# Second-layer experts: squares added up on VectorE ahead of TensorE's sums, and the split of the weights moved to other engines

### What does this kernel compute?

```python
def _wn(v, g):
    n = jnp.sqrt(jnp.sum(v * v, axis=-1, keepdims=True))
    return v / jnp.maximum(n, EPS) * g[:, None]
...
for i in range(E):                     # E = 8, D = 256, H = 1024
    mask = jnp.any(top_idx == i, axis=1).astype(xf.dtype)[:, None]
    xm = xf * mask
    W1 = _wn(w1_v[i], w1_g[i])
    h = xm @ W1.T + b1[i]
    h = h * jax.nn.sigmoid(h)
    W2 = _wn(w2_v[i], w2_g[i])
    out = out + mask * (h @ W2.T + b2[i])
```

### Which lines change?

At a hand-over the high parts of the next expert's weights (a copy with rounding) move from VectorE to ScalarE, and the low parts (raw minus high) from GpSimd to VectorE. Between the split of the rows and the scaling of the block's result, VectorE now adds up the tiles of squares: the two of the first matrix into one, the eight of the second into one. TensorE then sums over partitions one tile of the first matrix for each of its eight column groups, where there were two, and one tile of the second, where there were eight; it waits for the added squares and not for the squares. The first expert's weights, prepared in an earlier stage, are handled as before.

```diff
@@ -1017,6 +1017,13 @@
     return last
 
 
+def sum_added_squares(pe, keep, sums, ones):
+
+    for t in range(H1T):
+        pe.matmul(sums[:, t:t + 1], keep.square["w1"][:, 0, t * P:(t + 1) * P], ones[:, 0:1], start=True, stop=True)
+    return pe.matmul(sums[:, DIM:2 * DIM], ones[:, :], keep.square["w2"][:, 0, :], start=True, stop=True)
+
+
 def roots_of_sums(act, keep, sums):
 
     act.activation(keep.norm["w1"][:, :], sums[:, 0:H1T], ACT.Sqrt)
@@ -1258,6 +1265,7 @@
         raw_in = m.sem("raw_in")
 
         squared = m.primed("squared")
+        squares_added = m.sem("squares_added")
         high_done = m.primed("high_done")
         low_done = m.primed("low_done")
         summed = m.primed("summed")
@@ -1318,12 +1326,6 @@
             @block.gpsimd
             def _(pool):
 
-                def low_parts(e, n):
-                    pool.wait_ge(high_done, FIRST + e)
-                    pool.nop(nofuse=True)
-                    pool.tensor_tensor(w1[n][1][:, :, :], raw1[:, :, :], w1[n][0][:, :, :].bitcast(F32), ALU.subtract)
-                    pool.tensor_tensor(w2[n][1][:, :, :], raw2[:, :, :], w2[n][0][:, :, :].bitcast(F32), ALU.subtract).then_inc(low_done, 1)
-
                 def gather(j):
                     pool.wait_ge(token_ready, j + 1)
                     if not isinstance(j, int) or j > 0:
@@ -1345,8 +1347,6 @@
                 def expert(e, n, last):
                     begin = first_block(pool, e)
                     one_block(begin)
-                    if not last:
-                        low_parts(e + 1, 1 - n)
                     for_rest(pool, begin, e, one_block)
 
 
@@ -1371,6 +1371,10 @@
                     act.activation(square1[:, :, :], raw1[:, :, :], ACT.Square)
                     act.activation(square2[:, :, :], raw2[:, :, :], ACT.Square).then_inc(squared, 1)
 
+                def high_parts(e, n):
+                    act.activation(w1[n][0][:, :, :], raw1[:, :, :], ACT.Copy)
+                    act.activation(w2[n][0][:, :, :], raw2[:, :, :], ACT.Copy).then_inc(high_done, 1)
+
                 def roots(e, n):
                     act.wait_ge(summed, FIRST + e)
                     act.wait_ge(scale_ready, e)
@@ -1394,6 +1398,7 @@
                     one_block(begin, n)
                     if not last:
                         squares(e + 1)
+                        high_parts(e + 1, 1 - n)
                         roots(e + 1, 1 - n)
                     for_rest(act, begin, e, lambda j: one_block(j, n))
 
@@ -1405,9 +1410,9 @@
             def _(pe):
 
                 def norms(e):
-                    pe.wait_ge(squared, FIRST + e)
+                    pe.wait_ge(squares_added, e)
                     pe.wait_ge(root_done, FIRST + e - 1)
-                    sum_squares(pe, keep, sums, ones).then_inc(summed, 1)
+                    sum_added_squares(pe, keep, sums, ones).then_inc(summed, 1)
 
                 def transpose(j):
                     pe.wait_ge(gathered, (j + 1) * 16 * WB)
@@ -1454,10 +1459,19 @@
             @block.vector
             def _(dve):
 
-                def high_parts(e, n):
-                    dve.wait_ge(raw_in, e * 32)
-                    dve.tensor_copy(w1[n][0][:, :, :], raw1[:, :, :])
-                    dve.tensor_copy(w2[n][0][:, :, :], raw2[:, :, :]).then_inc(high_done, 1)
+                def low_parts(e, n):
+                    dve.wait_ge(high_done, FIRST + e)
+                    dve.tensor_tensor(w1[n][1][:, :, :], raw1[:, :, :], w1[n][0][:, :, :].bitcast(F32), ALU.subtract)
+                    dve.tensor_tensor(w2[n][1][:, :, :], raw2[:, :, :], w2[n][0][:, :, :].bitcast(F32), ALU.subtract).then_inc(low_done, 1)
+
+                def add_squares(e):
+
+                    dve.wait_ge(squared, FIRST + e)
+                    dve.tensor_tensor(square1[:, 0, :], square1[:, 0, :], square1[:, 1, :], ALU.add)
+                    for half in (H1T // 2, H1T // 4):
+                        dve.tensor_tensor(square2[:, 0:half, :], square2[:, 0:half, :], square2[:, half:2 * half, :], ALU.add)
+                        dve.drain()
+                    dve.tensor_tensor(square2[:, 0, :], square2[:, 0, :], square2[:, 1, :], ALU.add).then_inc(squares_added, 1)
 
                 def scales(e, n):
 
@@ -1483,7 +1497,7 @@
                     dve.drain()
                     dve.tensor_tensor(flat[1], turned[:, :], flat[0].bitcast(F32), ALU.subtract).then_inc(rowsT_ready, 1)
 
-                def one_block(e, j, n):
+                def one_block(e, j, n, squares_of=None):
                     dve.wait_ge(down_done, FIRST + j)
                     for p in range(PAIRS):
                         dve.wait_ge(h_ready, FIRST + j * H1T + 2 * p + 2)
@@ -1493,6 +1507,8 @@
                     split_rowsT(j + 1)
                     dve.wait_ge(gathered, (j + 2) * 16 * WB)
                     list_block(j + 2, gather_token).then_inc(token_ready, 1)
+                    if squares_of is not None:
+                        add_squares(squares_of)
                     dve.wait_ge(down_done, FIRST + j + 1)
                     dve.tensor_tensor(product[:, :, :], down[:, :].rearrange("p (s n) -> p s n", s=WB)[:, :, 0:DIM], scale2[n][:, None, :].to_broadcast([P, WB, DIM]), ALU.mult).then_inc(product_ready, 1)
                     dve.wait_ge(added, FIRST_DMA + j * 16 * WB)
@@ -1502,9 +1518,9 @@
 
                 def expert(e, n, last):
                     begin = first_block(dve, e)
-                    one_block(e, begin, n)
+                    one_block(e, begin, n, None if last else e + 1)
                     if not last:
-                        high_parts(e + 1, 1 - n)
+                        low_parts(e + 1, 1 - n)
                         scales(e + 1, 1 - n)
                     for_rest(dve, begin, e, lambda j: one_block(e, j, n))
 
```

### What does the profiler show before the change?

The page is one execution under the profiler, slowest core; times in us unless marked ns, Lnnn a source line. Parts: engine busy times, 40 slices in busy tenths (PEclk is TensorE's granted clock), DMA queues, the critical chain, the costliest instruction groups (busy, mean ns, idle before and its releaser), DMA issues. The chain is left out here.

```text
span 3610.8 us, 45093 instructions
## 1 busy us (share of the span) xinstructions
PE 3001.7 (83%) x14970; PEld 1708.2 (47%) x14971; DVE 2356.1 (65%) x3809; ACT 1367.1 (38%) x1613; POOL 821.7 (23%) x509
## 2 busy tenths in 40 slices
PE   7814899648899894899799899796999999999987
PEld 4513788548899892122222223221444444444443
DVE  4567566455666663876676677683677787776773
ACT  1200333113344441255455455454343443443331
POOL 2300455314444542011011011000211121121210
PEclk9955899768899897699999899998899999999998
DMA  3100444522222224312422321301010111011011
GB/s 121 70 31 0 100 93 93 120 104 74 70 59 58 51 37 80 65 36 26 69 41 25 69 44 22 60 5 50 12 34 7 44 48 42 10 57 56 6 45 59
DMA packets 121861, 189.34 MB, mean 52 GB/s; under 512 B 35453, under 2 KB 85650, under 8 KB 115280
## 3 DMA queue, kind: packets, MB, share of 16 engines
q1 hardware_dynamic: 94960, 152.80, 16.5%
q0 software_dynamic: 26752, 34.64, 5.9%
HBM read 124.65 MB, written 61.08 MB: 51 GB/s over the span
## 5 line engine op out<-in xcount | busy, mean ns | idle before, releaser
L2020 DVE TENSOR_REDUCE main_neg_max_half<-main_test 128x1 f32<-128x512 f32 x1024 | 652.7, 686 | 237.2 <-PE main_test L1843 230.4
L1950 ACT ACTIVATE main_probs<-main_score 128x1024 f32<-128x1024 f32 x512 | 501.7, 1024 | 438.7 <-PE main_score L1858 438.1
L1843 PE MATMUL main_test<-main_k_stack,main_q_stack 96*128 96x512 bf16 x1024 | 388.3, 411 | 114.1 <-DVE main_neg_max_half L2020 73.3
L2549 ACT ACTIVATE packed_probs<-packed_score 128x1024 f32<-128x1024 f32 x256 | 262.7, 1026 | 397.3 <-PE packed_score L2429 394.2
L2668 DVE TENSOR_REDUCE packed_neg_max_half<-packed_test 128x1 f32<-128x512 f32 x512 | 333.1, 686 | 96.2 <-PE packed_test L2410 92.1
L1843 PEld LDWEIGHTS main_test<-main_k_stack,main_q_stack 96*128 96x128 bf16 x1024 | 86.0, 98 | 521.5 <-DVE main_neg_max_half L2020 462.7
L1858 PE MATMUL main_score<-main_q_stack,main_k_stack 98*128 98x512 bf16 x1024 | 314.3, 390 | 19.7 <-ACT main_mod L1934 6.0
L1870 PE MATMUL main_acc<-main_probs,main_v 128*32 128x512 f32 x2048 | 280.0, 616 | 5.9 <-DVE main_context L2012 4.4
L2441 PE MATMUL packed_acc<-packed_probs,packed_v 128*64 128x512 f32 x1024 | 263.4, 622 | 0.0
L2410 PE MATMUL packed_test<-packed_k_a,packed_q_a 128*128 128x512 f32 x512 | 209.2, 451 | 57.5 <-DVE packed_neg_max_half L2668 46.8
L2613 POOL TENSOR_TENSOR packed_q_a<-packed_raw_q,packed_q_a 64x1024 fp32r<-64x1024 f32 x32 | 76.4, 2389 | 663.3 <-DVE packed_k_a L2665 617.1
(11 more groups left out here) (398 smaller groups left out, 6307.8 us busy)
## 6 DMA issues: line engine op xcount, KB each, us to landing
keep_ffn_w_raw<-in_l_w SPq DMA_DIRECT2D x16, 1024.0 KB, 6.0
keep_ffn_w_raw<-in_l_w SPq DMA_DIRECT2D x24, 512.0 KB, 4.5
main_q_stack<-scratch_q_parts SPq DMA_DIRECT2D x48, 256.0 KB, 9.7
main_k_stack<-scratch_k_parts SPq DMA_DIRECT2D x48, 256.0 KB, 19.1
packed_rden<-scratch_rden SPq DMA_DIRECT2D x32, 256.0 KB, 3.5
scratch_q_parts<-main_parts SPq DMA_DIRECT2D x8, 768.0 KB, 3.8
scratch_k_parts<-main_parts SPq DMA_DIRECT2D x8, 768.0 KB, 5.9
scratch_xn<-linattn_xn SPq DMA_DIRECT2D x4, 1024.0 KB, 6.6
```

What stands on the lines that cost most here:

```text
L1843: pe.matmul(take_test()[:, :], q_stack[0:STACK, h, t * P:(t + 1) * P], k_stack[0:STACK, h, chunk_at(chunk)], start=True, stop=True).then_i ...
L1950: act.activation(probs[t % 2][j][:, :], take_unit()[:, :], ACT.Exp).then_inc(unit_used, 1)
L2020: dve.tensor_reduce(neg_max_half[:, x // QC, x % QC:x % QC + 1], take_test()[:, :], AX.X, ALU.max, negate=True).then_inc(test_used, 1)
L2549: act.activation(probs[h % 2][t % RING][:, :], take_unit()[:, :], ACT.Exp).then_inc(unit_used, 1)
```

### How fast was the old version?

| | before |
|---|---|
| time, median of 3 runs | 3614.42 us (3614.17 to 3615.79) |
| the profiled execution: its time, its span | 3612.55 us, 3610.8 us |
| TensorE busy (PE), share of the span | 3001.7 us, 83% |
| VectorE busy (DVE) | 2356.1 us, 65% |
| ScalarE busy (ACT) | 1367.1 us, 38% |
| GpSimd busy (POOL) | 821.7 us, 23% |
| granted TensorE clock, mean | 0.902 of full speed |

### Faster or slower?

The kernel now needs 1.4% less time.

| | before | changed |
|---|---|---|
| time, median | 3614.3 us (4 runs) | 3563.38 us (3558.76 to 3570.22, 4 runs) |
| ratio to before, 95% interval | | 0.9861 [0.9842, 0.9881] |
| span of the profiled execution | 3610.8 us | 3558.4 us |
| GpSimd busy | 821.7 us | 775.0 us |
| ScalarE busy | 1367.1 us | 1392.3 us |

The change makes the kernel 50.9 us faster. Cut at three instructions that all kernels have (VectorE's first scale step of the experts, its first cast of the main attention, TensorE's first product of `packed_probs` into `packed_acc`), the profiled executions say where: the experts of the second layer went from 571.5 to 515.1 us (56.4 us less), while the main attention behind them went from 1180.7 to 1183.0 us, the last stage from 1035.7 to 1036.8 us, and the experts began 0.6 us later. 56.4 - 2.3 - 1.1 - 0.6 = 52.4 us, the difference of the spans.

A forecast was written before the change was run, and what follows sets the result against it. VectorE was taken to set the path to the down products at each hand-over. At 6.6 us saved, six hand-overs give 40 us and the other 4: 44 of 3614, about 3570 us; the range allows a saving of 28 to 58 us.

The forecast's parts named there:

- VectorE's step is held up by GpSimd: At the hand-over read, L1466 lasts 6.39 us until GpSimd's second low part ends; unhindered it would take 0.4 us.
- The prices on VectorE: Work added to VectorE at a hand-over: 3.5 us for adding up squares, 4.9 us for the low parts.
- VectorE stays the path: At the changed hand-over TensorE's up products and transposes end by 1209.5, before the down products at 1212.4; VectorE sets the path.
- the warning that the new wait could cost clock: TensorE might start each next block at half clock: 11 us lost against 6.6 saved, seven times, about 3645 us.
- The sum: Over the seven hand-overs: six give 40 us, the one without such idle time 4; 44 us of 3614 saved.
- the clock of the down products: TensorE's clock may also recover; no size of its own, only allowed for in the range, a saving of 28 to 58 us.

### Why was the prediction right, and where its sum was short?

The forecast was 3570 us, 44 us less than before; measured were 3563.4 us, 50.9 us less. The main cause: before, GpSimd subtracted the low parts of the next expert's weights (two passes of 5.1 us) just when VectorE had to make the scales, and VectorE's small scale step, 8 and 256 elements wide, lasted until GpSimd was done (6.39 us where it takes 0.36); TensorE then stood still for the hidden tiles, 32.8 us in six hand-overs. With the low parts alone moved from GpSimd to VectorE (adds and short sums in both kernels, high parts on VectorE in both) the time fell from 3632.2 to 3581.9 us. With the low parts alone put back on GpSimd in the changed kernel, it took 3628.7 us. With the high and low parts moved and TensorE's sums left long, the kernel took 3563.1 us on one chip and 3572.2 us on another, against 3612.5 and 3613.7 before. With the adds and short sums alone it took 3632.2 us.

At the first hand-over of the kernel before, GpSimd's second subtraction was over before VectorE's scale step came:

```profile
846.72 5.05 POOL L1325 TENSOR_TENSOR ffn_w_low<-keep_ffn_w_raw,ffn_w_high 128x2048 fp32r<-128x2048 f32 x1
```

```profile
852.25 0.37 DVE L1466 TENSOR_SCALAR keep_norm_w<-keep_norm_w 128x8 f32<-128x8 f32 x2 [11.73 <-ACT ffn_bias L1381]
```

- **VectorE's step is held up by GpSimd: right.** With the low parts back on GpSimd a small VectorE step was held at all seven hand-overs: the scale step for 10.0 to 10.3 us at four, a multiplication of 8 elements behind it for 8.8 to 9.4 us at three. In the first hand-over before the change GpSimd had finished at 851.77, and the step, coming at 852.25, took 0.37 us. The Trainium skill, "SBUF — State Buffer", section "Who interferes with whom", says that VectorE in a two-port mode and GpSimd share a pair of ports, and that the one that comes second is blocked for the other's whole instruction. The trace agrees as to the blocking; that VectorE's step was in such a mode, no run shows. The trace also shows more: of the step that began at 1208.09, during GpSimd's first subtraction, the first instruction alone lasted 6.19 us, to 1214.28, through the end of the first subtraction and the whole second (1214.25). And who came second is not plain: with the low parts back on GpSimd, the held step is recorded 0.16 to 0.41 us ahead of GpSimd's first subtraction.
- **The prices on VectorE: each right within half a microsecond.** Adds 3.5 us forecast, 3.6 measured (1189.10 to 1192.73); low parts 4.9 us forecast, 4.5 measured; from the squares to the next down products 15.1 us forecast, 14.4 measured at four hand-overs and 15.1 to 15.3 at the other three, where TensorE came last.
- **VectorE stays the path: right at four hand-overs of seven, and by less than forecast.** TensorE was to have 2.9 us to spare; at the four it had 0.5 to 0.7. At the first, fourth and sixth it came last itself: its sums ran at a mean clock of 0.50 and took 4.6 us instead of 2.5 to 3.0, which made the fourth and sixth 0.6 us longer than the seventh. At the seventh the clock fell in the up products and transposes, which took 7.6 us at 0.78 instead of 6.1 at 1.00. Of the warning that the new wait could cost clock, 11 us for each hand-over, little came true, and what did need not be the wait's: with the moved parts alone and no wait ahead of them, the long sums of the second to the seventh hand-over ran at 0.81 in one profile and at 0.67 to 1.00 in another.
- **The sum: short.** Forecast were 6.6 us for each of six hand-overs and 4, without a row for it, for the first, 44 us; the experts' stage gave 56.4. From the end of one block's down products to the end of the next's, the six gave 54.7 us and the first 2.7. The term that was short is the clock of the down products, kept out of the sum and left to the range: at the six they took 7.4 to 8.6 us at mean clocks of 0.65 to 0.77, behind 3.8 to 7.3 us of idle TensorE, and 5.9 us at 1.00 once that idle time was gone. This gave 12.9 us. Their earlier start gave 41.8 us, 7.0 for each of the six where 6.6 was forecast. When the high parts were put back on VectorE, the clock went with the idle time again: behind 1.3 to 1.5 us of it the down products ran at 1.00, behind 3.1 and 3.0 us at 0.78 and 0.65.
- **What the forecast did not ask: which half of the change pays.** Moving the parts gives 47.4 of the 57.3 us of the seven hand-overs; the adds and short sums give 9.9, of which 2.8 at the first. At the seventh the sums lost 6.4 us (8.9 to 2.5), but 2.4 went into the wait for the adds, 1.4 into up products at a lower clock, and 0.9 into the idle 0.59 us and a slightly longer stretch of down products: 1.7 us are left. In the stage the adds saved 10.1 and 11.8 us. At the end this shows as 10.7 us in one comparison and as nothing in another.
- **Between stage and end.** Of the 56.4 us, 52.4 reach the end of the profiled execution; 2.3 us went in the main attention behind the experts. With added squares TensorE waited 77 to 79 us there for VectorE's maxima, without them 72 to 73. No run shows why.

### What carries over to other kernels?

When a tiny instruction shows a long duration, look at what its neighbour on the other engine does in that time and where both end: here a scale step ended with GpSimd's subtraction at six hand-overs of seven, and moving the subtraction alone to the very engine that it held up was worth 47 us in its stage. Less work on the busiest engine pays only if that engine is what the next step waits for: the same short sums, with their adds, made the stage 8.7 us longer before the blockage was gone. Where an idle gap ends, price the work behind it at the clock that it will then have. And read every repeat of a stage before you multiply one by their number: the seven hand-overs here were not alike.

### What did the runs show of the hardware?

- With the low parts back on GpSimd, VectorE's step waited out two GpSimd instructions in a row, not one: 10.02 us for 5.17 and 5.08 us (they overlap by 0.6 us in the record).
- GpSimd's issue of an indirect transfer took longer while VectorE subtracted the low parts: 2.7 us at all seven hand-overs of the changed kernel, where its median in the kernel before was 1.67 and its longest 1.87. This holds for the first of two such issues; the second, also during the subtractions, took 1.8 us.

```profile
1195.13 2.74 POOL L1344 DMA_INDIRECT scratch_x<-ffn_result,ffn_add_token  x1 [2.74 <-DVE ffn_result L1517]
```

- TensorE's granted clock fell behind an idle stretch of 5.4 us to a mean of 0.77 for the next 7.4 us; with the parts moved alone, without any idle stretch and with the full sums ahead, up and down products ran at 1.00.
